# A vision-transformer block rewritten with a token-major residual in ten tiles

## The diff under test

The residual stream is kept token-major: the 1,216 tokens of all images lie in ten tiles of up to 128 tokens, 256 features along the free axis. Patch products have the patches as the stationary side and the 256 weight columns as the moving side, and the class tokens, position embeddings and biases come from memory as a table that is added. Projection and feed-forward output are formed token-major as well, so that only the normalized tiles are transposed. Latents, queries, keys and values are formed for groups of four images, with products of 64 rows issued in pairs on the two row halves (queries with keys, values of two images each), and the value latents on the two column halves. The attention runs in sixteen units of two images. All inputs are loaded into buffers of their own. The spreading of the values moves from GpSimd to VectorE, straight out of the accumulators, and ScalarE's copy of them is gone. GpSimd sums the hidden values of the first four chunks of the feed-forward part; for the last three TensorE sums them with diagonal weights. The repeated warming products are gone except for eight at the start.

```diff
-QB = 4
-NQ = IMAGES // QB
-QT = QB * T
-HALF = QT // 2
+GI = 4
+UI = 2
+NU = IMAGES // UI
+UT = UI * T
+TOKENS = IMAGES * T
+NT = 10
+TS = [128 * t for t in range(NT - 1)] + [TOKENS - UT]
+TN = [128] * (NT - 2) + [TOKENS - UT - 128 * (NT - 2), UT]
+CHUNKS = [(0,), (1, 2), (3, 4), (5, 6), (7,), (8,), (9,)]
+FRONT = {1: 5, 3: 6, 5: 7, 7: 8, 9: 9}
-WARM = 6
+WARM = 8
...
         def _(sp):
-            def load(q):
...
-                    sp.wait_ge(hT_done, 2 * q)
-                sp.dma_start(x_sb[:].rearrange("p k n -> p (k n)"),
-                             xT[bass.ds(q, 1)].rearrange("a p n -> (a p) n")).then_inc(x_in, 16)
...
+            for t in range(5, NT):
+                sp.dma_start(x_sb[:, t], xT[t]).then_inc(x_in[t], 16)
+                sp.dma_start(tok[:, t], table[t]).then_inc(table_in[t], 16)
+            for t in range(NT):
+                sp.wait_ge(o_made, t + 1)
+                sp.dma_start(out[TS[t]:TS[t] + TN[t]], tok[0:TN[t], t, 0, :]).then_inc(o_out, 16)
...
         def _(pool):
-            def spread_v(q):
...
+            def fold_on(i):
...
+                pool.tensor_tensor(g[:, first:first + n], hid[:, b, 0, 0:n], hid[:, b, 1, 0:n],
+                                   ALU.add).then_inc(g_made, 1)
...
         def _(act):
-            def copy_v(q, i):
...
-                act.activation(V3[:, i, :, :], v_ps, ACT.Copy).then_inc(V_copied, 1)
...
             def half(u):
                 q = u // 2
                 if u % 2 == 0 and q + 1 < NG:
                     keep_lat(q + 1)
                 if u > 0:
                     keep_yT(u - 1)
                 keep_PT(u)
...
                 if u % 2 == 0 and q + 1 < NG:
                     keep_qk(q + 1)
                 if u - 1 in FRONT:
                     keep_xnT(FRONT[u - 1])
                 if u + 1 < NU:
                     exponentials(u + 1)
...
         def _(dve):
+            def spread_v(q):
+                dve.wait_ge(V_done, q + 1)
...
+                for i in range(2):
+                    last = dve.tensor_tensor(
+                        Vbd[:, q % 2, 2 * i:2 * i + 2, :, 0:HD],
+                        bank[0:S3 * T, 6 + i, :].rearrange("p (b h d) -> p b h d", b=2, h=HEADS),
+                        block.unsqueeze(1).unsqueeze(3).to_broadcast([S3 * T, 2, HEADS, HD]), ALU.mult)
...
+            def softmax(u):
+                dve.wait_ge(S_done, u + 1)
+                dve.tensor_reduce(smax[:, u % 2], scores_in(u), AX_X, ALU.max).then_inc(max_done, 1)
...
+                for h in range(2):
+                    dve.tensor_tensor(P[:, u % 2, :, 4 * h:4 * h + 4, :], ..., ALU.subtract).then_inc(sub_done, 1)
...
             def half(u):
                 q = u // 2
                 if u - 1 in FRONT:
                     normalize1(FRONT[u - 1])
                 if u % 2 == 1 and q + 1 < NG:
                     spread_v(q + 1)
                 if u in (2, 4, 6, 9, 11, 12, 14, 15):
                     residual2(...)
                 if u + 1 < NU:
                     softmax(u + 1)
                 if u in (2, 4, 6, 8, 9, 11, 12, 14):
                     normalize2(...)
                 if u in FRONT:
                     add_h(FRONT[u])
                     stats1(FRONT[u])
...
                 weighted_values(u)
...
         def _(pe):
-            def keep_busy(n, count, width=256):
-                for _ in range(count):
-                    mm(bank[:, n, 0:width], warm_in[:, 0:128], warm_in[:, 0:width], start=True, stop=True)
...
-            def patches(q, c, src=x_sb, dst=hT_ps, ks=range(KC)):
-                for k in ks:
-                    last = mm(dst[:, c, :], w_tok[:, c, k, :], src[:, k, :], start=(k == 0), stop=(k == KC - 1))
...
-            def token_major(q, dst=h_ps):
...
+            def patches(t, ks=range(KC), dst=4):
+                n = TN[t]
+                for k in ks:
+                    last = mm(tile_in(dst, t), x_sb[:, t, k, 0:n], w_tok[:, k, :], start=(k == 0), stop=(k == KC - 1))
...
             def queries_keys(q):
...
                 for c in range(DC):
+                    mm(q_ps[:, c, :], wqk_heads[0:LAT, cols], lat_qk[0:LAT, q, :], start=True, stop=True)
+                    last = mm(k_ps[:, c, :], wqk_heads[LAT:128, cols], lat_qk[LAT:128, q, :], start=True, stop=True)
...
-                for u in range(2):
-                    last = mm(v_ps[:, u, :], lat_v[:, 2 * i + u, :, :].rearrange("p g t -> p (g t)"), wvh[:],
-                              start=True, stop=True)
...
+                for b in range(2):
+                    for i in range(2):
+                        rows = slice(64 * i, 64 * i + 64)
+                        last = mm(bank[0:S3 * T, 6 + i, b * D:(b + 1) * D],
+                                  lat_v[rows, q, b, :, :].rearrange("p g t -> p (g t)"), wvh[rows, :],
+                                  start=True, stop=True)
...
-            def h2_transposes(q, dst=h2_ps, src=h2T):
...
+            def hidden_sum(i, dst):
+                pe.wait_ge(hid_made, TAIL + i + 1)
+                for k in range(KH):
...
+                    last = mm(bank[:, dst, 0:CN[i]], diag[:, k, :], hid[:, i % 2, k, 0:CN[i]],
+                              start=(k == 0), stop=(k == KH - 1))
...
+            def half(u):
+                q = u // 2
+                if q + 1 < NG:
+                    if u % 2 == 0:
+                        pe.wait_ge(V_kept, q + 1)
+                        latents(q + 1)
+                    else:
+                        values(q + 1)
+                if u > 0:
+                    y_transposes(u - 1)
+                p_transposes(u)
...
+                if u + 1 < NU:
+                    scores(u + 1)
...
+                if u % 2 == 0 and q + 1 < NG:
+                    queries_keys(q + 1)
+                if u - 1 in FRONT:
+                    xn_transposes(FRONT[u - 1])
+                if u in FRONT:
+                    t = FRONT[u]
+                    pe.wait_ge(x_in[t], 16)
+                    pe.wait_ge(xnT_kept, t)
+                    patches(t)
...
+                attend(u)
...
+            for u in range(NU):
+                half(u)
```

More of the change, by code:

```diff
@@ L217, in build @@
[L217 to L225, removed]
-        blk = ctx.enter_context(nc.Block())
[L228 to L239, removed]
@@ L264, in store @@
-            def store(q, src=o):
-                sp.wait_ge(o_made, q + 1)
-                sp.dma_start(out[bass.ds(q, 1)].rearrange("a p n -> (a p) n"),
-                             src[:].rearrange("p c n -> p (c n)")).then_inc(o_out, 16)
[L269 to L273, removed]
-            load(2)
-            steps(sp, step, peeled=1)
-            for q in (LAST4, LAST3, LAST2):
-                store(q)
@@ L297, in weigh_hidden @@
-            def weigh_hidden(q, part, src=hid, dst=hidw, parts=None):
-                rows = slice(part * KH // 2, (part + 1) * KH // 2)
-                pool.wait_ge(hid_made, 2 * q + part + 1 if parts is None else parts)
-                if again(q) and part == 0 and dst is hidw:
-                    pool.wait_ge(g_made, q)
-                pool.tensor_tensor(dst[:, rows, :], src[:, rows, :],
-                                   fw2[:, rows].unsqueeze(2).to_broadcast([128, KH // 2, QT]), ALU.mult).then_inc(hidw_made, 1)
@@ new lines, in weigh, with fold @@
+            def weigh(i, part):
+                n, b, rows = CN[i], i % 2, slice(4 * part, 4 * part + 4)
+                pool.wait_ge(hid_made, 2 * i + part + 1)
+                pool.tensor_tensor(hid[:, b, rows, 0:n], hid[:, b, rows, 0:n],
+                                   fw2[:, rows].unsqueeze(2).to_broadcast([128, 4, n]), ALU.mult).then_inc(weighed, 1)
+            def fold(i):
+                n, b = CN[i], i % 2
+                pool.wait_ge(weighed, 4 * i + 2)
+                pool.tensor_tensor(hid[:, b, 0:4, 0:n], hid[:, b, 0:4, 0:n], hid[:, b, 4:8, 0:n],
+                                   ALU.add).then_inc(weighed, 1)
@@ new lines, in _ @@
+            add_bproj(0)
+            add_bproj(1)
+            add_bproj(2)
+            add_table(6)
+            rstd_1(4)
+            pool.tensor_tensor(diag[:], ident.unsqueeze(1).to_broadcast([128, KH, 128]),
+                               fw2.unsqueeze(2).to_broadcast([128, KH, 128]), ALU.mult).then_inc(set_pool, 1)
+            add_bproj(3)
+            add_bproj(4)
+            def half(u):
+                if u == 4:
+                    rstd_2(1)
+                    weigh(0, 0)
+                    add_bout(1)
+                if u == 5:
+                    weigh(0, 1)
+                    fold(0)
+                if u == 9:
+                    rstd_2(4)
+                    weigh(1, 1)
+                if u in FRONT:
+                    rstd_1(FRONT[u])
+                    add_bproj(FRONT[u])
+                if u == 1:
+                    add_table(7)
+                if u == 2:
+                    rstd_2(0)
+                    pool.wait_ge(set_dve, 4)
```

(290 more changed lines are left out.)

1096 lines of the change are left out of this document (415 added, 681 removed).

## The program it belongs to

```python
def reference(x, cls_tok, ...):                 # x: 32 images, 3 x 96 x 96, float32
    h = patches(x) @ W.T + b                     # 36 patches of 768 -> 256 each
    h = concat([class_token, h]) + pos_embedding
    h = concat([cls_tok, h])                     # T = 38 tokens of 256
    n = layernorm(h)
    q, k, v = (n @ w_lat @ w_heads for each)     # 256 -> 64 -> 256, 16 heads of 16
    att = softmax(where(causal, q @ k.T * 0.25, -inf))
    h = h + (att @ v) @ w_proj + b_proj
    s = layernorm(h) @ Win + bin_                # 256 -> 64
    hid = relu(s[..., None] * W1 + b1)           # 64 x 16 hidden values a token
    g = einsum('btmh,mh->btm', hid, W2) + b2
    return h + g @ Wout + bout                   # 32 x 38 x 256
```

## Where the time went without the edit

| what | value |
|---|---|
| median of 3 runs | 165.95 us (165.12 to 166.71) |
| profiled execution, its own time | 164.61 us |
| its span in the profile | 162.8 us |
| mean granted TensorE clock | 0.958 |
| TensorE busy | 146.2 us (90%) |
| TensorE weight loads busy | 120.1 us (74%) |
| VectorE busy | 111.5 us (69%) |
| ScalarE busy | 84.7 us (52%) |
| GpSimd busy | 68.7 us (42%) |
| read from and written to memory | 5.46 MB and 1.25 MB |

### Profiler output for the unedited kernel

How to read it: one execution, slowest core, us unless ns; L and a number is a source line. 1 busy time by engine, 2 the same in 40 slices (tenths; PEclk the granted TensorE clock), 3 DMA queues, 4 the chain that set the end, 5 groups by cost and what they waited for, 6 DMA issues and landing times.

```text
span 162.8 us, 4197 instructions
## 1 busy us (share of the span) xinstructions
PE 146.2 (90%) x1566; PEld 120.1 (74%) x1566; DVE 111.5 (69%) x290; ACT 84.7 (52%) x206; POOL 68.7 (42%) x94
## 2 busy tenths in 40 slices
PE   6989989999999979998999899989975989889193
PEld 1987767788978967887798778977862878667172
DVE  4156509436881779677957795779589197699993
ACT  3001424453647964796379637963886448433500
POOL 3125032334035563566356635753575041765200
PEclk9999987999999999999999999999998699999759
DMA  5960210000110030012001200100010001000102
GB/s 157 416 224 0 54 59 0 4 2 4 57 52 2 4 107 6 0 40 82 27 0 38 93 15 0 38 0 0 0 38 4 0 2 42 0 0 4 38 0 77
DMA packets 3324, 6.87 MB, mean 42 GB/s; under 512 B 368, under 2 KB 2032, under 8 KB 3312
## 3 DMA queue, kind: packets, MB, share of 16 engines
q1 hardware_dynamic: 2736, 5.46, 9.9%
q10 hardware_dynamic: 576, 1.25, 2.0%
HBM read 5.46 MB, written 1.25 MB: 41 GB/s over the span
## 4 chain that ended last, share of the span: by engine, by line
PE 56%; DVE 22%; ACT 7%; issue 6%; DMA 4%; POOL 1%; SPq 1%; DVEq 1%; ACTq 0%
PE bank L763 10%; PE bank L802 5%; DVE smax L579 5%; PE bank L815 5%; PE bank L719 4%; DMA x_sb<-in_xT 4%; PE bank L834 4%; DVE P L583 4%; DVE st L545 4%; PE bank L753 3%; PE bank L751 3%; PE bank L826 3%; ACT P L415 3%; PE bank L728 3%; PE bank L856 2%
## 5 line engine op out<-in xcount | busy, mean ns | idle before, releaser
L315 POOL TENSOR_TENSOR Vbd<-V,small 114x256 f32<-114x256 f32 x32 | 18.8, 618 | 32.9 <-ACT V L394 25.0
L728 PE MATMUL bank<-x_sb,w_tok 128*128 128x144 f32 x192 | 26.9, 296 | 0.8 <-DMA x_sb<-in_xT 0.5
L728 PEld LDWEIGHTS bank<-x_sb,w_tok 128*128 128x128 f32 x192 | 24.8, 194 | 2.7 <-issue 1.5
L295 POOL TENSOR_TENSOR rstd<-ve,minus_half 76x2 f32<-76x2 f32 x16 | 11.2, 697 | 27.2 <-DVE ve L551 26.6
L302 POOL TENSOR_TENSOR hidw<-hid,small 128x608 f32<-128x608 f32 x13 | 16.0, 1232 | 14.7 <-ACT hid L451 14.7
L451 ACT ACTIVATE hid<-s,small 128x152 f32<-128x152 f32 x52 | 21.9, 518 | 0.0
L545 DVE BATCH_NORM_STATS2 st<-bank 76x6 f32<-76x256 f32 x32 | 12.1, 418 | 14.1 <-PE bank L842 7.6
L763 PE MATMUL bank<-att_w,lat_v 64*114 64x256 f32 x64 | 18.0, 402 | 2.4 <-ACT V L394 2.3
L415 ACT ACTIVATE P<-P 76x304 f32<-76x304 f32 x32 | 13.7, 455 | 12.1 <-DVE P L583 12.1
L579 DVE TENSOR_REDUCE smax<-bank 76x8 f32<-76x304 f32 x32 | 14.1, 461 | 8.1 <-PE bank L790 8.0
L719 PE MATMUL bank<-warm_in 128*128 128x256 bf16 (+1 forms) x94 | 17.2, 337 | 1.2 <-DVE warm_in L518 1.2
(11 more groups left out here) (82 smaller groups left out, 266.5 us busy)
## 6 DMA issues: line engine op xcount, KB each, us to landing
x_sb<-in_xT SPq DMA_DIRECT2D x7, 432.0 KB, 3.3
out<-o SPq DMA_DIRECT2D x7, 152.0 KB, 1.8
ffn_w<-in_ffn_w SPq DMA_DIRECT2D x1, 512.0 KB, 7.4
att_w<-in_att_w ACTq DMA_DIRECT2D x1, 448.0 KB, 6.8
x_sb<-in_xT SPq DMA_DIRECT2D x2, 216.0 KB, 3.6
w_tok<-in_wT ACTq DMA_DIRECT2D x2, 192.0 KB, 3.8
w_tok<-in_wT ACTq DMA_DIRECT2D x1, 384.0 KB, 4.9
out<-o_last SPq DMA_DIRECT2D x1, 152.0 KB, 1.8
```

The lines of the kernel that those rows point to most:

```text
L315: last = pool.tensor_tensor(Vbd[:, b, :, :, 0:HD], V3[:, b // 2, b % 2, :].rearrange("p (s a d) -> p s a d", s=STRIPS, a=2), block.unsquee ...
L728: last = mm(dst[:, c, :], w_tok[:, c, k, :], src[:, k, :], start=(k == 0), stop=(k == KC - 1))
```

## On the chip

The changed kernel takes 183.94 us (median of 4 runs, 182.82 to 184.13), the kernel before 165.82 us on the same chip: 1.108 times as long, with a 95% interval of 1.101 to 1.115. The profiled execution took 184.13 us, its span is 182.3 us and the mean granted TensorE clock 0.858 (before 162.8 us and 0.958). A kernel's time in this document is the median of its runs, without those that lay more than 1.5% above its fastest and had a lower granted clock.

The account below looks back on a forecast made before the run. TensorE was taken to bound the kernel, falling from 146 to about 111 us; sixteen steps of about 100 us, 20 of start and 15 of tail were put at about 137 us of span, so 140 us, between 130 and 153.

Parts of the forecast that it names:

- That TensorE bounds the kernel, and what is taken off it counts: Whole kernel: TensorE busy 146.2 of 162.8 us, so its savings count unless another engine's chain takes its place.
- the way to slower: Short steps leave TensorE waiting, its clock halves without warming products, sixteen steps at 8.3 us make 170 us; slower 0.12.
- TensorE comes to 111 us: TensorE's busy time after the change: 146 - 14 - 10 - 9 - 6 - 3 + 3 + 4, about 111 us.
- constant products: Warming products inside the stages, 14.5 us, go off TensorE; put at -14 in the sum.
- values, paired: Value products, 18.0 us on 64 rows, become pairs on two row halves; if these overlap, 9 us stay.
- queries and keys, paired: Queries and keys, 6.2 us for keys and about as much for queries, are paired and lose about 6 us.
- 6 to 6.5 us a step: Each of sixteen two-image steps, held by one chain; about 100 us in all, TensorE filling about 5 us each.
- 20 us of start: Ahead of the sixteen steps: some 20 us, for five patch tiles and more bytes to load.
- 15 us of tail: Behind the sixteen steps: a tail of 15 us.
- about 137: Span of the whole changed kernel in us, from steps, start and tail; measured time put 2 to 3 us above.
- The chain of one unit: Scores, maximum, two subtractions, exponential, transposes, next scores hold each step; VectorE puts normalization and patch additions ahead of weighting.
- Without the warming products: In the short steps, TensorE's granted clock falls to half without these products; part of the 170 us case, slower 0.12.

Follow-up runs that it names:

- the kernel with all 105 constant products: The changed kernel with 105 products on a constant put back on TensorE in ten places, nine of them waits of 1.2 to 2.8 us: 167.77 us.

## Looking back

### Why the prediction was wrong

The forecast was 140 us (130 to 153), faster; measured were 183.94 us, 18.1 us slower. The main cause is that the changed kernel leaves TensorE waiting in its short units, and that TensorE's clock falls to half behind such waits. It idles 34.5 us (16.6 before), and half clock (1.2 instead of 2.4 GHz) adds 21.7 us (6.1 before); the 14.0 us of work that the change saves are less than these. Useless products on a constant, 12.0 us of them put mostly into nine of the waits, brought the changed kernel to 167.77 us with the clock at 0.986; eight of them inside one wait of 1.67 us brought 5.2 us.

**That TensorE bounds the kernel, and what is taken off it counts: right, and incomplete.** Its work did shrink. But the sum put nothing for the clock, which was priced only in the way to slower, with 8.3 us for each of the sixteen steps, 170 us in all and a chance of 0.12. That way is what happened: the clock fell in seven stretches, and 15 of the profile's 40 slices show less than full clock. A step took 8.0 us, a little under that price; the time went past 170 us because start and tail took 55 us where 35 were put.

**"TensorE comes to 111 us": wrong by 15.** Weighted with the clock its work is 126.1 us. The terms were off by more: they take 35 us off, measured are 14.0, and 6 of these 21 us are hidden because the sum began with 146 us of busy time, in which half clock had 6.1. By groups, in us at full clock:

| group | before | changed | forecast of the difference | measured |
|---|---|---|---|---|
| constant products | 12.5 | 3.4 | -14 | -9.1 |
| transposes to token-major | 8.3 | 0 | -10 | -8.3 |
| values, paired | 16.9 | 8.4 | -9 | -8.5 |
| queries and keys, paired | 5.3 | 4.7 | -6 | -0.5 |
| value latents | 5.3 | 3.3 | -3 | -2.0 |
| patches | 26.2 | 28.0 | +3 | +1.8 |
| hidden sums | 0 | 5.7 | +4 | +5.7 |
| attention times values | 9.2 | 12.7 | 0 | +3.4 |
| scores with mask | 14.1 | 16.1 | 0 | +2.0 |
| projection and output | 13.8 | 15.9 | 0 | +2.1 |

The largest error of a term is queries and keys. The groups' 6.2 and 5.6 us were added, but both were busy at the same time: before, the eight records of a step ran together from 65.60 to 66.39 us of its trace, 0.29 us long (one 0.39) and starting 0.01 to 0.12 us behind one another. They overlapped already, and in pairs they take 0.73 us instead of 0.79 at full clock. The constant products' 14.5 us overlapped other products and ran in part at half clock; at full clock they were 9.8 us. The value products, which all lay on one row half, did halve as forecast. The last three groups were put at nothing and grew by 7.5 us. Half of the attention products now load 64 columns instead of 38, which at full clock takes 137 ns instead of 114 a load; why the other two grew was not looked into.

**"6 to 6.5 us a step", 20 us of start, 15 us of tail: wrong.** A step is one unit of two images, sixteen in all. These parts make 135 us, not the "about 137" of the forecast. The timeline gives them as follows, with the units from the transposes of the first unit's exponentials to the last unit's attention products (in brackets what the forecast put):

| us | length | work at full clock | added by half clock | idle |
|---|---|---|---|---|
| start | 28.7 (20) | 23.4 | 0 | 5.4 |
| sixteen units | 127.2 (100) | 92.1 (80) | 16.9 | 18.2 (20) |
| tail | 26.4 (15) | 10.6 | 4.8 | 10.9 |
| all | 182.3 (135) | 126.1 (111) | 21.7 | 34.5 (24) |

The idle time inside the units was about what the forecast left for it. What failed there is that these waits were taken to cost their own length alone, while the half clock behind them adds 1.1 us a step, and that a step's work is 5.8 us and not 5; at the two ends idle time was put at 4 us and is 16.3.

The chain of one unit was seen, also that VectorE has other work in it, but not that its normalization can be stopped. In the changed kernel it works from one buffer to another in SBUF, the on-chip memory, while GpSimd runs operations of 1.3 to 2.4 us on the hidden values; the same instruction takes 0.4 us at the shortest and up to 3.05 us beside them. Before, it read from the accumulators, and all 32 took 526 to 540 ns, ten of them inside a GpSimd operation of 1.5 us:

```profile
L558 DVE TENSOR_SCALAR xn<-bank,mv,rstd 76x256 f32<-76x256 f32 x32 | 15.8, 532 | 1.4 <-POOL rstd L295 1.3
```

With GpSimd's operations cut into pieces the kernel took 172.74 us; its span is 11.6 us shorter, and half clock adds 10.9 us less. The Trainium skill, page "SBUF — State Buffer", section "SBUF: two separate sides", states that VectorE (in a mode that uses both read ports) and GpSimd take one port pair in turn, for a whole instruction, and that the other stands still meanwhile. The trace agrees: the normalization that began 0.34 us behind a GpSimd operation of 1.89 us ended 0.14 us behind it.

**"Without the warming products" as the reason for the clock: half right.** Taking them out of the kernel before made no difference that can be seen (164.34 us, with them 165.52): without them its loop is still busy 77.37 of 80 us, at full clock, and its tail is set by VectorE. It is the waits that cost the clock; the constant products only hide them. The Trainium skill, page "TensorE: Matmul & The Clock Gate", section "HAM oscillation — how this bites in real kernels", describes a kernel in which waits for data bring the clock down and each following group of products starts at half rate. The trace agrees in kind, with 12.74 us of products at half clock behind a wait of 1.67 us; the waits of that page's kernel are longer, about 3 to 5 us.

With the constant products and GpSimd's pieces together the changed kernel runs at full clock and takes 165.12 us, like the kernel before. Its span of 162.8 us is then still 28 us above the forecast's parts: 11 us in the units (6.9 us each) and 17 us at the two ends (29.2 and 22.7 us). By kind, 128.5 us are the kernel's own work, where 111 were put, and 34.3 us are waits, 12.0 of them filled with constant products, where 24 were put. How fast the units would be if those waits were scheduled away, with the transposes a unit later or the normalization on another engine, was not tried.

### What to carry to other kernels

A saving on the engine that bounds is worth its time only if the engine stays as densely busy: here 14.0 us of work went, but behind the first tiles ten waits of 1.2 to 2.8 us came to 19.2 us (before, two waits, 5.3 us together), and half clock to another 21.7. Before adding two groups' busy times, look in the timeline whether they overlap already. When an operation of VectorE moves from the accumulators to SBUF on both sides, look at what GpSimd runs at that moment, and how long each of its instructions is.

### What the runs showed of the hardware

Products of 64 rows on the two row halves overlap even in the order of the kernel before, where the queries' two products are issued ahead of the keys' two: eight records in 0.79 us from the first start to the last end, where four records of the same 152 columns on all 128 rows took 0.68 us.

After a wait of 1.67 us the clock stayed at half for 13.7 us, with TensorE busy 93% of it, while other stretches ended after 3.4 us. With eight constant products in that wait the clock did not fall there, but it fell behind a later wait of 1.10 us, for 3.4 us. The length of a wait alone does not decide: in the kernel with all 105 constant products a wait of 1.11 us at the same place, and one of 2.57 us, left the clock at full. What decides on the fall, and on the length of the stretch, was not found.

Cutting a GpSimd operation into pieces frees VectorE only where GpSimd pauses between them: beside an addition of 0.72 us and four pieces of 0.70 us without a pause one normalization took 3.55 us instead of 0.4.
